# Segment sums of a graph network: sums of one chunk instead of two, a wait for every fourth unit, and border copies inside the loop

## The chip, the core and the metric

The kernel runs on one NeuronCore of a Trainium2 chip. The metric is the device time of one execution in microseconds (us). Names in the profile: PE is TensorE (PEld its weight loads), DVE VectorE, ACT ScalarE, POOL GpSimd, SP the engine whose queue issues plain DMAs; "DVEq" and the like are an engine's own register and control instructions.

## The reference, cut to what matters

A network of four layers on a graph with 3125 nodes of 256 features and 100,000 edges. Two of its layers hold a segment sum, which is where the change lies. With `src` and `dst` the ends of the edges:

```
layer 1:  index = src * 7 + edge_type            (21875 segments)
          mean  = segment_sum(x[dst], index) / max(count, 1)
          out   = mean.reshape(n, -1) @ weights
layer 2:  h     = x @ W
          norm  = dinv[src] * edge_weight * dinv[dst]
          out   = segment_sum(h[src] * norm, dst) + bias
```

In the kernel both have become the same thing: for each edge a row of 256 numbers is fetched from a table in memory (in layer 1 the features are multiplied with the 7 weight matrices first, so that a table row belongs to a node and an edge type), is weighted, and is added to the row of the node that the edge belongs to.

## The kernel before, in words

**The order of the edges.** Two sorts at the start of the kernel (`order_by_dst`, `order_by_src`) put the 100,000 edges in the order of the node that they are summed into. The sorted edges are cut into chunks of 128 (`P`), one edge per partition; a chunk is one column of the tensors `node`, `row` (which table row to fetch) and `w` (the weight). There are 782 chunks (`MAIN_S`). The nodes are cut into 25 tiles of 125 (`R`, `TILES`).

**The pass of sums** is `build_sums`, called by `layer1` as "sum1" and by `layer2` as "sum2" (lines 3036 and 3060). Three engines run their own loops over units of `G` = 4 chunks:

- GpSimd issues one indirect DMA per chunk (a gather of 128 table rows of 1 KB, line 661) into one of `LANES_S` = 9 row buffers. From unit 9 on it waits before each unit until the matmuls of the unit 9 earlier are done (semaphore `summed`, line 653).
- DVE makes one-hot matrices (line 675): for each chunk a 128 x 125 matrix with the weight of an edge in the column of its node within the tile. There are 10 buffers for them. Six units later (`BEHIND`) it adds the sums of a unit to the accumulator `acc` in SBUF (lines 678 to 686). Which of the 25 tiles a sum goes to is known only at run time: line 680 loads the tile's number into a register for each add. Each add waits for the one before it (`added`).
- PE multiplies one-hot by rows (line 711), and leaves the sums in 16 PSUM slots (`SLOTS_S`). It waits for the one-hots, for the gathers of the unit, and for the adds that free the slots (lines 706 to 709).

**Sums of two chunks.** Before the change, PE accumulates `HALF_S` = 2 consecutive chunks into one PSUM slot, and DVE adds the slot once, to one tile. So a unit has 2 adds, 16 slots hold 8 units, and a pass has 415 adds.

**Chunks at the border of two tiles.** A group of chunks that is summed together goes to the tile of its first edge. Where a tile begins inside a group, its first edges would be lost; so for each of the 24 inner borders the group is repeated at the end of the list, this time with the later tile (`EXTRA_S` = 24 x 2 = 48 chunks, 830 in all, 208 units). An edge whose node lies outside the tile that its group is added to gets a one-hot row of zeros.

**Preparation.** `prepare_sums` (line 594) runs on DVE before the loop. It copies `node` and `w`, lets PE spread the first node of each group over all partitions, works out the tile of each group, counts how many groups lie before each border, and then takes 24 turns (lines 620 to 625), each with an index load and three copies of two columns (node, weight, table row) to the end of the list. Line 627 subtracts the tile's first node from all nodes, and line 669 clears `acc`. Only then do the one-hots begin. GpSimd's loop starts at once, and fetches the first 36 chunks meanwhile.

**Other lines that the prediction names.** In the second sort, PE transposes the keys (line 222), and ACT and DVE move the result on (lines 240 and 280), while GpSimd gathers small records (line 568).

The heart of the loops before:

```python
                    if u >= LANES_S:
                        pool.wait_ge(s["summed"], u - LANES_S + 1)
...
                for n in range(SUM_UNITS + BEHIND):
                    if n < SUM_UNITS:
                        make_hot(n)
                    if n >= BEHIND:
                        add(n - BEHIND)
```

Of the kernel before, what the change touches and what calls it, by code (L numbers as in the profile page):

```python
# [7 lines left out]
I32 = mybir.dt.int32  # L8
ALU = mybir.AluOpType
# [4 lines left out]
R = 125  # L14
TILES = NODES // R
CHUNKS = EDGES // R
G = 4
# [7 lines left out]
P = 128  # L25
ROWS_A = 1024
SORTED = P * ROWS_A
CHUNKS_S = 784
# [2 lines left out]
COLS_S = UNITS_S * G  # L31
BIG = 200000.0
LANES_S = 9
HALF_S = 2
MAIN_S = 782
EXTRA_S = (TILES - 1) * HALF_S
SUM_COLS = MAIN_S + EXTRA_S
SUM_UNITS = -(-SUM_COLS // G)
SUMS_S = SUM_COLS // HALF_S
HOTS_S = 10  # L40
SLOTS_S = 16
BEHIND = 6
HOTS = 4
REC = 4
REC_LANES = 8
# [41 lines left out]
@contextmanager  # L87
def phase(nc, tag, *names):

    sems = {n: nc.alloc_semaphore(f"{tag}_{n}") for n in names}  # L90
    yield sems
    nc.clear_and_free_semaphores(list(sems.values()))
    nc.all_engine_barrier()
# [7 lines left out]
def col_of(ap, n):  # L101

    return ap.unsqueeze(2).to_broadcast([ap.shape[0], ap.shape[1], n])
# [487 lines left out]
            own(v.tensor_copy(o["row"][:], o["record"][:, :, 0]))  # L591


def prepare_sums(nc, c, dve, pe_done, to_pe, own, b, node, tile_of, row, w):

    v = nc.vector
    main, extra = slice(0, MAIN_S), slice(MAIN_S, SUM_COLS)
    halves, extras = slice(0, MAIN_S // HALF_S), slice(MAIN_S // HALF_S, SUMS_S)
    if tile_of is None:
        own(v.tensor_copy(b["node"][:, main], node[:, main]))  # L600
    else:
        own(v.tensor_copy(b["tile"][:, 0:UNITS_1], tile_of[:, 0:UNITS_1]))
        own(v.scalar_tensor_tensor(b["node"][:, 0:CHUNKS_S].rearrange("p (u g) -> p u g", g=G), col_of(b["tile"][:, 0:UNITS_1], G), float(R), node[:, 0:CHUNKS_S].rearrange("p (u g) -> p u g", g=G), ALU.mult, ALU.add))
    own(v.tensor_copy(b["w"][:, main], w[:, main]))
    v.tensor_copy(b["tile"][:, extras], c["iota"][:, 1:TILES]).then_inc(to_pe, 1)
    dve.wait_ge(pe_done, 1)
    own(v.tensor_scalar(b["tile"][:, halves], b["first_p"][:, 0:MAIN_S // HALF_S], -62.0, 1.0 / R, ALU.add, ALU.mult))
    own(v.tensor_scalar(b["tile"][:, halves], b["tile"][:, halves], 8388608.0 * 1.5, -8388608.0 * 1.5, ALU.add, ALU.add))
    own(v.tensor_scalar(b["less"], b["tile"][0:R, halves], c["part"][0:R], 0.5, ALU.subtract, ALU.is_lt))
    own(v.tensor_reduce(b["cnt"][:], b["less"], AX, ALU.add))  # L610
    own(v.tensor_scalar(b["none"][:], b["cnt"][:], 0.5, 1.0e5, ALU.is_lt, ALU.mult))
    own(v.tensor_scalar(b["cnt"][:], b["cnt"][:], -1.0, 0.0, ALU.add, ALU.max))
    own(v.tensor_scalar(b["spread"][:, 0, :], c["ident"][0:R, 0:TILES - 1], b["cnt"][:], float(HALF_S), ALU.mult, ALU.mult))
    v.tensor_scalar(b["spread"][:, 1, :], c["ident"][0:R, 0:TILES - 1], b["none"][:], None, ALU.mult).then_inc(to_pe, 1)
    own(v.tensor_copy(b["tile_i"][:], b["tile"][:]))
    own(v.tensor_scalar(b["tile"][:], b["tile"][:], float(R), None, ALU.mult))
    dve.wait_ge(pe_done, 2)
    own(v.tensor_copy(b["again"][:], b["again_p"][:, 0, :]))
    own(v.tensor_tensor(b["tile"][:, extras], b["tile"][:, extras], b["again_p"][:, 1, :], ALU.add))
    for k in range(TILES - 1):  # L620
        at = dve.value_load(b["again"][0:1, k:k + 1], min_val=0, max_val=MAIN_S - HALF_S)
        to = MAIN_S + k * HALF_S
        v.tensor_copy(b["node"][:, to:to + HALF_S], b["node"][:, bass.ds(at, HALF_S)])
        v.tensor_copy(b["w"][:, to:to + HALF_S], b["w"][:, bass.ds(at, HALF_S)])
        last = v.tensor_copy(b["row"][:, to - MAIN_S:to - MAIN_S + HALF_S], row[:, bass.ds(at, HALF_S)])
    own(last)
    own(v.tensor_tensor(b["node"][:].rearrange("p (u g) -> p u g", g=HALF_S), b["node"][:].rearrange("p (u g) -> p u g", g=HALF_S), col_of(b["tile"][:], HALF_S), ALU.subtract))


def build_sums(nc, c, tag, table, node, tile_of, row, w, acc):  # L630
# [5 lines left out]
    with ExitStack() as ctx:  # L636
        sb = lambda n, sh, d=F32: ctx.enter_context(nc.sbuf_tensor(f"{tag}_{n}", sh, d))
        rows = [sb(f"rows{l}", [P, G, D]) for l in range(LANES_S)]
        hot = [sb(f"hot{l}", [P, G, R]) for l in range(HOTS_S)]
        b = {"node": sb("node", [P, SUM_COLS]), "w": sb("w", [P, SUM_COLS]), "row": sb("row", [P, EXTRA_S], I32), "tile": sb("tile", [P, SUMS_S]),  # L640
             "tile_i": sb("tile_i", [P, SUMS_S], I32), "less": acc[:].rearrange("p t d -> p (t d)")[:, 0:MAIN_S // HALF_S], "cnt": sb("cnt", [R, 1]), "none": sb("none", [R, 1]),
             "spread": sb("spread", [R, 2, TILES - 1]), "again": sb("again", [P, TILES - 1], I32)}
        sums = ctx.enter_context(nc.psum_tensor(f"{tag}_sum", [P, SLOTS_S, D], F32))
        slot = lambda h: sums[0:R, h % SLOTS_S, :]
        halves = MAIN_S // HALF_S
        b["first_p"], b["again_p"] = sums[:, 0:4, :].rearrange("p s d -> p (s d)"), sums[:, 4, 0:2 * (TILES - 1)].rearrange("p (k t) -> p k t", k=2)
        with phase(nc, tag, "ready", "firsts", "cleared", "chain", "hot", "added", "summed", *[f"rows_in{l}" for l in range(LANES_S)]) as s, nc.Block() as block:  # L647
            @block.gpsimd
            def _(pool):
                for u in range(SUM_UNITS):  # L650
                    l = u % LANES_S
                    if u >= LANES_S:
                        pool.wait_ge(s["summed"], u - LANES_S + 1)
                    for k in chunks(u):
                        if k < MAIN_S:
                            at = row[:, k:k + 1]
                        else:
                            if k == MAIN_S:
                                pool.wait_ge(s["cleared"], 1)
                            at = b["row"][:, k - MAIN_S:k - MAIN_S + 1]  # L660
                        nc.gpsimd.indirect_dma_start(rows[l][:, k % G, :], None, table, bass.IndirectOffsetOnAxis(ap=at, axis=0)  # L661
                                                     ).then_inc(s[f"rows_in{l}"], 16)

            @block.vector
            def _(dve):
                v = nc.vector
                own = Chain(dve, s["chain"])
                prepare_sums(nc, c, dve, s["firsts"], s["ready"], own, b, node, tile_of, row, w)
                v.memset(acc[:], 0.0).then_inc(s["cleared"], 1)

                def make_hot(u):
                    if u >= HOTS_S:
                        dve.wait_ge(s["summed"], u - HOTS_S + 1)
                    for k in chunks(u):
                        last = v.tensor_scalar(hot[u % HOTS_S][:, k % G, :], c["iota"][:, 0:R], b["node"][:, k:k + 1], b["w"][:, k:k + 1], ALU.is_equal, ALU.mult)  # L675
                    last.then_inc(s["hot"], 1)

                def add(u):
# [9 lines left out]
                dve.wait_ge(s["cleared"], 1)  # L688
                for n in range(SUM_UNITS + BEHIND):
                    if n < SUM_UNITS:  # L690
                        make_hot(n)
                    if n >= BEHIND:
                        add(n - BEHIND)

# [2746 lines left out]
```

## Time and profile before

| | |
|---|---|
| median of 3 runs | 10107.92 us (10107.76 to 10111.58) |
| the profiled execution, its own time | 10133.58 us |
| its span in the profile | 10131.8 us |
| instructions in the profile | 97631 |
| granted TensorE clock, mean | 0.789 of full speed |
| pass "sum1" (first gather to last add) | 3607.5 to 4822.8 us |
| pass "sum2" | 5353.1 to 6567.1 us |

The profile is of one execution. Rows of the timeline give the start in us from the beginning of the span, the length in us, the engine, the line of the kernel, the operation, its output and inputs, how many instructions of the kind follow each other, and in brackets how long the engine was idle before and what ended that ("issue": nothing that the profile shows; "remote": a semaphore whose last step the profile can't put down to an instruction). In the windows, each engine has its busy time and, in brackets, the number of its instructions that started there. The granted clock is a share of 2.4 GHz, so 0.50 is the lower of the two levels, 1.2 GHz.

### The profile page before, as it was taken

The numbers are of one execution on the slowest core, as the hardware profiler recorded it, in microseconds if no ns is written. First come the engines' busy times: TensorE is split into PE (matmuls) and PEld (weight loads), VectorE is DVE, ScalarE is ACT, GpSimd is POOL, SyncE is SP. The second block draws the span as 40 slices with busy tenths as digits, with TensorE's granted clock in tenths as the row PEclk, the third lists the DMA queues.
The fourth block names the chain that finished last, engine by engine and source line by source line (L and its number), as shares of the span: only waits on it lengthen the run. The fifth ranks groups of instructions, "written<-read, shape, count | busy, mean of one in ns | idle before, by whom it ended". The sixth has DMA issues, their size and how long they took to land. (4 is left out here: it accounts for less than half of the span.)

```text
span 10131.8 us, 97631 instructions
## 1 busy us (share of the span) xinstructions
PE 6172.4 (61%) x27856; PEld 4734.8 (47%) x27856; DVE 5008.2 (49%) x13919; ACT 2035.5 (20%) x5038; POOL 4420.1 (44%) x4312
## 2 busy tenths in 40 slices
PE   0002207999986844444753544453955888887699
PEld 0001106888874533333532333343943777776466
DVE  7645406888874533333343333383123676666533
ACT  0001003444442300000220000022212233333322
POOL 0566775666640046666005666502021576664000
PEclk9998658999997966666766666675977777777799
DMA  1000003333320233333002333302951233332000
GB/s 34 6 2 11 9 2 99 83 83 83 83 68 12 67 94 94 93 92 92 13 17 75 92 94 92 87 0 88 315 181 36 72 85 83 82 82 56 11 13 19
DMA packets 399360, 683.94 MB, mean 68 GB/s; under 512 B 152511, under 2 KB 265896, under 8 KB 398333
## 3 DMA queue, kind: packets, MB, share of 16 engines
q0 software_dynamic: 202048, 467.56, 17.0%
q1 hardware_dynamic: 196788, 210.16, 6.5%
q8 instruction: 234, 3.83, 0.2%
q14 instruction: 290, 2.38, 0.1%
HBM read 618.09 MB, written 59.21 MB: 67 GB/s over the span
## 5 line engine op out<-in xcount | busy, mean ns | idle before, releaser
L727 POOL DMA_INDIRECT att_rows<-el_table,dst_order_row x1520 | 1597.8, 1051 | 920.3 <-issue 387.5
L711 PE MATMUL sum_sum<-sum_rows,sum_hot 128*125 128x256 f32 x3320 | 1111.5, 465 | 1295.4 <-issue 1132.1
L711 PEld LDWEIGHTS sum_sum<-sum_rows,sum_hot 128*125 128x125 f32 x3320 | 762.8, 231 | 1643.7 <-issue 1388.2
L661 POOL DMA_INDIRECT sum_rows<-rel_table,src_order_row x782 | 745.7, 954 | 1009.5 <-ACTq L647 625.7
L661 POOL DMA_INDIRECT sum_rows<-el_table,dst_order_row x782 | 746.6, 955 | 928.7 <-ACTq L647 545.9
L686 DVE TENSOR_TENSOR gnn_acc<-gnn_acc,sum_sum 125x256 f32 x830 | 347.3, 418 | 1533.4 <-remote 632.2
L568 POOL DMA_INDIRECT dst_order_record<-records,dst_order_row x784 | 838.8, 1070 | 594.4 <-PEq L471 297.0
L675 DVE TENSOR_SCALAR sum_hot<-iota,sum_node,sum_w 128x125 f32<-128x125 f32 x1660 | 470.4, 358 | 0.1
L1205 PE MATMUL att_sum<-att_rows,att_hot 128*125 128x265 f32 x1280 | 433.7, 496 | 23.3 <-ACT att_part L1272 17.5
L727 POOL DMA_INDIRECT dst_order_record<-el_table,dst_order_row x240 | 276.5, 1152 | 385.9 <-SPq L1029 240.1
L869 PE MATMUL att_found<-gnn_to_dst,att_hot_t 125*128 x1760 | 437.8, 392 | 4.6 <-ACT att_hot_t L918 3.8
L893 PE MATMUL att_sum<-att_rows,att_hot 128*125 128x261 f32 x1760 | 427.0, 384 | 2.4 <-ACT att_rows L931 2.4
L859 PE MATMUL att_turn_p<-ident,att_hot 128*125 128x128 f32 x880 | 155.5, 300 | 391.5 <-DVE att_hot L737 379.2
L931 ACT ACTIVATE att_rows<-att_rows,att_p 128x257 f32<-128x257 f32 x880 | 375.8, 498 | 0.0
L1205 PEld LDWEIGHTS att_sum<-att_rows,att_hot 128*125 128x125 f32 x1280 | 299.1, 246 | 103.0 <-issue 34.8
L869 PEld LDWEIGHTS att_found<-gnn_to_dst,att_hot_t 125*128 125x128 f32 x1760 | 319.7, 192 | 40.1 <-issue 5.3
L1170 PEld LDWEIGHTS att_found<-layer_a_dst,att_hot_t 125*128 125x128 f32 x1760 | 279.0, 228 | 126.0 <-issue 104.8
L893 PEld LDWEIGHTS att_sum<-att_rows,att_hot 128*125 128x125 f32 x1760 | 314.2, 188 | 47.8 <-ACT att_rows L931 2.5
L813 DVE CUSTOM_DVE_ANT_0 att_high<-att_high,att_att 128x256 f32<-128x256 f32 x880 | 319.9, 418 | 0.0
L859 PEld LDWEIGHTS att_turn_p<-ident,att_hot 128*125 128x125 f32 x880 | 113.9, 188 | 433.4 <-DVE att_hot L737 431.4
L1170 PE MATMUL att_found<-layer_a_dst,att_hot_t 125*128 x1760 | 255.2, 268 | 92.5 <-ACT att_hot_t L1231 46.9
L222 PE MATMUL src_order_turned<-ident,src_order_keys 128*128 128x128 f32 x112 | 27.6, 428 | 416.2 <-DVE src_order_keys L253 361.1
(785 smaller groups left out, 12726.9 us busy)
## 6 DMA issues: line engine op xcount, KB each, us to landing
block_w<-in_L_ffn_W_dram SPq DMA_DIRECT2D x112, 512.0 KB
block_w<-in_L_ffn_W_dram SPq DMA_DIRECT2D x56, 1024.0 KB
att_rows<-el_table,dst_order_row POOLq DMA_INDIRECT x1520
rel_table<-open_st SPq DMA_DIRECT2D x25, 784.0 KB
dst_order_record<-records,dst_order_row POOLq DMA_INDIRECT x784
sum_rows<-rel_table,src_order_row POOLq DMA_INDIRECT x782
sum_rows<-el_table,dst_order_row POOLq DMA_INDIRECT x782
pairs<-zeros SPq DMA_DIRECT2D x1, 7168.0 KB
```

Source lines behind the costliest of these rows:

```text
L568: nc.gpsimd.indirect_dma_start(o["record"][:, k, :], None, o["records"], bass.IndirectOffsetOnAxis(ap=o["row"][:, k:k + 1], axis=0)).then_ ...
L661: nc.gpsimd.indirect_dma_start(rows[l][:, k % G, :], None, table, bass.IndirectOffsetOnAxis(ap=at, axis=0)).then_inc(s[f"rows_in{l}"], 16)
L675: last = v.tensor_scalar(hot[u % HOTS_S][:, k % G, :], c["iota"][:, 0:R], b["node"][:, k:k + 1], b["w"][:, k:k + 1], ALU.is_equal, ALU.mult)
L686: v.tensor_tensor(to, to, slot(h), ALU.add).then_inc(s["added"], 1)
L711: last = nc.tensor.matmul(slot(k // HALF_S), hot[u % HOTS_S][:, k % G, :], rows[l][:, k % G, :], start=(k % HALF_S == 0), stop=(k % HALF_S ...
L727: nc.gpsimd.indirect_dma_start(rows[l][:, g, 0:width], None, table, bass.IndirectOffsetOnAxis(ap=o["row"][:, k:k + 1], axis=0)).then_inc(s ...
L813: last = v.tensor_tensor_reduce(high[:, g, :], high[:, g, :], att[:], 0.8, 0.0, ALU.mult, ALU.add, score[u % 2][:, g:g + 1])
L869: last = t.matmul(found[:, g, :], hot_t[u % TURNED][:, g * P:(g + 1) * P], nodes_of_unit(to_dst, tile), start=True, stop=True)
L893: last = t.matmul(sums[u % 2][:, 0:S], hot[u % HOTS][:, g, :], rows[u % LANES_A][:, g, :], start=(g == 0), stop=(g == G - 1))
L931: last = a.activation(own_rows[:, g, 0:D + 1], own_rows[:, g, 0:D + 1], ACT.Copy, scale=p[u % 2][:, g:g + 1])
L1170: done = t.matmul(found[u % 2][:, g, 0:H], hot_t[u % 2][:, g * P:(g + 1) * P], nodes_of_unit(to_dst, tile), start=True, stop=True)
L1205: done = t.matmul(sums[u % SUMS_B][:, 0:W + 1], hot[u % HOTS_B][:, g, :], rows[u % LANES_B][:, g, :], start=(g == 0), stop=(g == G - 1))
```

## The change

`HALF_S` becomes 1: each chunk is its own sum, in its own PSUM slot, with its own add. A repeated border group is then one chunk (24 instead of 48 in all; 806 chunks, 202 units, the last of two chunks), 16 slots hold 4 units, and a pass has 806 adds. `TOLD_S` = 4 is new: GpSimd waits on `summed` only before every fourth unit, and then for as many sums as the next four units need. The 24 turns leave `prepare_sums` and become `repeat_border`, called once in each of the units 40 to 63 of DVE's loop (`BORDERS_S`); a new semaphore `borders` tells GpSimd and DVE's own loop when they are done, which is asked for before the first repeated chunk. The weights of the main chunks are no longer copied, and the node within the tile gets a tensor of its own (`rel`).

```diff
-HALF_S = 2
+HALF_S = 1
+TOLD_S = 4
+BORDERS_S = 40
...
-    own(v.tensor_copy(b["w"][:, main], w[:, main]))
...
-    for k in range(TILES - 1):
-        at = dve.value_load(b["again"][0:1, k:k + 1], min_val=0, max_val=MAIN_S - HALF_S)
-        to = MAIN_S + k * HALF_S
-        v.tensor_copy(b["node"][:, to:to + HALF_S], b["node"][:, bass.ds(at, HALF_S)])
-        v.tensor_copy(b["w"][:, to:to + HALF_S], b["w"][:, bass.ds(at, HALF_S)])
-        last = v.tensor_copy(b["row"][:, to - MAIN_S:to - MAIN_S + HALF_S], row[:, bass.ds(at, HALF_S)])
-    own(last)
-    own(v.tensor_tensor(b["node"][:].rearrange("p (u g) -> p u g", g=HALF_S), b["node"][:].rearrange("p (u g) -> p u g", g=HALF_S), col_of(b["tile"][:], HALF_S), ALU.subtract))
+    by_half = lambda ap: ap.rearrange("p (u g) -> p u g", g=HALF_S)
+    own(v.tensor_tensor(by_half(b["rel"][:, main]), by_half(b["node"][:, main]), col_of(b["tile"][:, halves], HALF_S), ALU.subtract))
+
+def repeat_border(nc, dve, b, k, row, w):
+    v = nc.vector
+    at = dve.value_load(b["again"][0:1, k:k + 1], min_val=0, max_val=MAIN_S - HALF_S)
+    to = MAIN_S + k * HALF_S
+    v.tensor_scalar(b["rel"][:, to:to + HALF_S], b["node"][:, bass.ds(at, HALF_S)], b["tile"][:, MAIN_S // HALF_S + k:MAIN_S // HALF_S + k + 1], None, ALU.subtract)
+    v.tensor_copy(b["w"][:, to - MAIN_S:to - MAIN_S + HALF_S], w[:, bass.ds(at, HALF_S)])
+    return v.tensor_copy(b["row"][:, to - MAIN_S:to - MAIN_S + HALF_S], row[:, bass.ds(at, HALF_S)])
...
-                    if u >= LANES_S:
-                        pool.wait_ge(s["summed"], u - LANES_S + 1)
+                    ahead = min(u + TOLD_S, SUM_UNITS) - LANES_S
+                    if u % TOLD_S == 0 and ahead > 0:
+                        pool.wait_ge(s["summed"], ahead)
...
-                                pool.wait_ge(s["cleared"], 1)
+                                pool.wait_ge(s["borders"], TILES - 1)
...
-                        last = v.tensor_scalar(hot[u % HOTS_S][:, k % G, :], c["iota"][:, 0:R], b["node"][:, k:k + 1], b["w"][:, k:k + 1], ALU.is_equal, ALU.mult)
+                        last = v.tensor_scalar(hot[u % HOTS_S][:, k % G, :], c["iota"][:, 0:R], b["rel"][:, k:k + 1], w[:, k:k + 1] if k < MAIN_S else b["w"][:, k - MAIN_S:k - MAIN_S + 1], ALU.is_equal, ALU.mult)
...
                     if n < SUM_UNITS:
+                        if n * G <= MAIN_S < n * G + G:
+                            dve.wait_ge(s["borders"], TILES - 1)
                         make_hot(n)
+                    if 0 <= n - BORDERS_S < TILES - 1:
+                        repeat_border(nc, dve, b, n - BORDERS_S, row, w).then_inc(s["borders"], 1)
```

## Rows read from the trace of the kernel before

**Rows 1.** Costliest groups of instructions (page): lines 711, 661, 686 and 675, whole execution.

```profile
L711 PE MATMUL sum_sum<-sum_rows,sum_hot 128*125 128x256 f32 x3320 | 1111.5, 465 | 1295.4 <-issue 1132.1
...
L661 POOL DMA_INDIRECT sum_rows<-rel_table,src_order_row x782 | 745.7, 954 | 1009.5 <-ACTq L647 625.7
...
L686 DVE TENSOR_TENSOR gnn_acc<-gnn_acc,sum_sum 125x256 f32 x830 | 347.3, 418 | 1533.4 <-remote 632.2
...
L675 DVE TENSOR_SCALAR sum_hot<-iota,sum_node,sum_w 128x125 f32<-128x125 f32 x1660 | 470.4, 358 | 0.1
```

**Rows 2.** Timeline of the first pass's opening: start, length, engine, line [idle before].

```profile
3607.53 0.95 POOL L661 DMA_INDIRECT sum_rows<-rel_table,src_order_row  x1 [625.65 <-ACTq L647]
...
3647.49 0.17 DVE L623 COPY sum_node<-sum_node 128x2 f32 x1 [5.43 <-issue]
...
3655.20 0.17 DVE L623 COPY sum_node<-sum_node 128x2 f32 x1 [4.70 <-issue]
...
3659.08 0.17 DVE L623 COPY sum_node<-sum_node 128x2 f32 x1 [0.56 <-issue]
...
3660.01 0.17 DVE L623 COPY sum_node<-sum_node 128x2 f32 x1 [0.56 <-issue]
...
3677.14 7.22 DVE L675 TENSOR_SCALAR sum_hot<-iota,sum_node,sum_w 128x125 f32<-128x125 f32 x28
...
3681.98 0.97 POOL L661 DMA_INDIRECT sum_rows<-rel_table,src_order_row  x1 [29.48 <-PE sum_sum L711]
```

**Rows 3.** Timeline: one-hots at full speed, last gather, adds of the tail.

```profile
3685.17 1.10 DVE L675 TENSOR_SCALAR sum_hot<-iota,sum_node,sum_w 128x125 f32<-128x125 f32 x4
...
3687.09 1.10 DVE L675 TENSOR_SCALAR sum_hot<-iota,sum_node,sum_w 128x125 f32<-128x125 f32 x4
...
4806.17 0.95 POOL L661 DMA_INDIRECT sum_rows<-rel_table,sum_row  x1 [0.30 <-issue]
...
4814.44 0.42 DVE L686 TENSOR_TENSOR gnn_acc<-gnn_acc,sum_sum 125x256 f32 x1 [0.41 <-DVE gnn_acc L686]
4815.20 0.42 DVE L686 TENSOR_TENSOR gnn_acc<-gnn_acc,sum_sum 125x256 f32 x1 [0.34 <-DVE gnn_acc L686]
4816.03 0.42 DVE L686 TENSOR_TENSOR gnn_acc<-gnn_acc,sum_sum 125x256 f32 x1 [0.41 <-DVE gnn_acc L686]
...
4822.40 0.42 DVE L686 TENSOR_TENSOR gnn_acc<-gnn_acc,sum_sum 125x256 f32 x1 [0.41 <-DVE gnn_acc L686]
```

**Rows 4.** Windows, both main stretches: length, busy us (count) by engine, clock, DMA.

```profile
3682.00:4807.10 1125.10, 544.09 (x1617) 370.03 (x1615) 365.95 (x1204) 0.00 (x0) 757.15 (x794) 0.64 0.32 93
5427.60:6551.80 1124.20, 540.79 (x1626) 371.89 (x1624) 365.48 (x1208) 0.00 (x0) 757.27 (x794) 0.64 0.32 93
```

**Rows 5.** Timeline of GpSimd over one cycle from rest to rest.

```profile
3954.66 0.94 POOL L661 DMA_INDIRECT sum_rows<-rel_table,src_order_row  x1 [4.79 <-remote]
3955.91 0.94 POOL L661 DMA_INDIRECT sum_rows<-rel_table,src_order_row  x1 [0.30 <-issue]
...
3994.34 0.94 POOL L661 DMA_INDIRECT sum_rows<-rel_table,src_order_row  x1 [4.73 <-remote]
```

**Rows 6.** List of waits, first pass: engine, line, releaser, us, times, longest.

```profile
POOL sum_rows L661 <- remote: 139.3, 43, 4.9
```

**Rows 7.** Windows, same cycle: the stretch after a rest, and the next.

```profile
3954.66:3965.46 10.80, 10.80 (x44) 8.98 (x43) 8.81 (x30) 0.00 (x0) 8.36 (x9) 0.86 0.33 92
3965.46:3990.50 25.04, 6.39 (x12) 2.82 (x11) 3.89 (x12) 0.00 (x0) 18.36 (x20) 0.55 0.36 105
```

**Rows 8.** Line 680, first pass: count, ns minimum/median/maximum.

```profile
L680 DVEq TENSOR_LOAD <-sum_tile_i x415: 3/301/1396, 3681.3 to 4821.6; - x139
...
L680 DVEq SEQ_ASSERT  x415: 2/23/1386, 3681.9 to 4822.2; - x139
```

**Rows 9.** Timeline of PE and DVE at one turn of the sort beside gathers.

```profile
578.26 1.97 PE L222 MATMUL src_order_turned<-ident,src_order_keys 128*128 128x128 f32 x8 [21.69 <-issue]
...
590.61 0.42 DVE L280 COPY src_order_keys<-src_order_turned 128x256 f32<-128x256 f32 x1 [12.41 <-remote]
```

More of the change, by code:

```diff
@@ L591, in _, with prepare_sums @@
             own(v.tensor_copy(o["row"][:], o["record"][:, :, 0]))
-def prepare_sums(nc, c, dve, pe_done, to_pe, own, b, node, tile_of, row, w):
+def prepare_sums(nc, c, dve, pe_done, to_pe, own, b, node, tile_of):
     v = nc.vector
@@ L639, in build_sums @@
         hot = [sb(f"hot{l}", [P, G, R]) for l in range(HOTS_S)]
-        b = {"node": sb("node", [P, SUM_COLS]), "w": sb("w", [P, SUM_COLS]), "row": sb("row", [P, EXTRA_S], I32), "tile": sb("tile", [P, SUMS_S]),
+        b = {"node": sb("node", [P, CHUNKS_S]), "rel": sb("rel", [P, SUM_COLS]), "w": sb("w", [P, EXTRA_S]), "row": sb("row", [P, EXTRA_S], I32), "tile": sb("tile", [P, SUMS_S]),
              "tile_i": sb("tile_i", [P, SUMS_S], I32), "less": acc[:].rearrange("p t d -> p (t d)")[:, 0:MAIN_S // HALF_S], "cnt": sb("cnt", [R, 1]), "none": sb("none", [R, 1]),
@@ L646, in build_sums @@
         b["first_p"], b["again_p"] = sums[:, 0:4, :].rearrange("p s d -> p (s d)"), sums[:, 4, 0:2 * (TILES - 1)].rearrange("p (k t) -> p k t", k=2)
-        with phase(nc, tag, "ready", "firsts", "cleared", "chain", "hot", "added", "summed", *[f"rows_in{l}" for l in range(LANES_S)]) as s, nc.Block() as block:
+        with phase(nc, tag, "ready", "firsts", "cleared", "borders", "chain", "hot", "added", "summed", *[f"rows_in{l}" for l in range(LANES_S)]) as s, nc.Block() as block:
             @block.gpsimd
@@ L667, in _ @@
                 own = Chain(dve, s["chain"])
-                prepare_sums(nc, c, dve, s["firsts"], s["ready"], own, b, node, tile_of, row, w)
+                prepare_sums(nc, c, dve, s["firsts"], s["ready"], own, b, node, tile_of)
                 v.memset(acc[:], 0.0).then_inc(s["cleared"], 1)
```

## The prediction

> **What bounds the kernel now.** I read the page's table of costly groups first, to find the change's lines. The two passes of `build_sums` hold the gathers of L661, the matmuls of L711, the adds of L686 and the one-hots of L675 [rows 1]. In both passes GpSimd has most of the work by time, and no other engine is near full; which wait ends last had to be read inside a pass.
>
> So next came the timeline of the first pass. It starts its gathers at 3607.53 and ends with the last add at 4822.40 (+0.42) [rows 2, 3], 1215.3 us; the second, with 794 gathers after its first wait too, takes the same in its main stretch [rows 4], and I count everything twice. The pass has three parts. **Opening**: 36 gathers go out, then GpSimd waits 29.48 us for a first sum, since DVE is still copying repeated chunks (L623 to L625, 24 turns) and clearing `acc`, up to the first one-hots at 3677.14 [rows 2]. That part ends at 3681.98, after 74.4 us. **Main stretch**: 794 gathers in 1125.1 us, 1.417 us each [rows 4]. **Tail**: 15.7 us after 4807.1.
>
> A gather goes out every 1.25 us when nothing stops it (3954.66 to 3955.91) [rows 5]. The rest of the 1.417 us is rests: GpSimd waits 43 times, 139.3 us in the first pass, for what the list of waits calls "remote" [rows 6]; that is the wait for `summed`. A typical one is 4.79 us long, and the next comes 28 gathers later, 3954.66 to 3994.34, 39.7 us [rows 5].
>
> Why PE is late is seen in the stretches of that cycle [rows 7]. For 10.8 us after a rest PE runs 44 matmul records (8 are a unit: 5.5 units). For the next 25.0 us, while gathers go on undisturbed, it runs 12 (1.5 units), at a granted clock of 0.55, near its 1.2 GHz level, and mostly idle at "issue". DVE falls from 30 records to 12. DVE's register instructions show the same: `TENSOR_LOAD` takes 301 ns as a rule and up to 1396, `SEQ_ASSERT` 23 and up to 1386 [rows 8]. The repeat copies in the opening show it with no PE work about: a turn takes 0.94 us once gathers have paused (3659.08 to 3660.01), but 7.7 us late among them (3647.49 to 3655.20) [rows 2]. And in the sort, beside gathers, PE's eight transposes end at 580.2, yet ACT and DVE start on them at 590.61 [rows 9]. I read this as: with gathers back to back for some 10 us, instructions and signals of PE and DVE get through slowly, to about an eighth of their pace in those turns, until GpSimd rests. Then **the number of instructions per gather sets how often GpSimd must rest**.
>
> **The change, part by part (per pass).**
>
> *Fewer chunks.* 806 gathers instead of 830, 202 units instead of 208: 24 times 1.25 is 30 us off, and 24 pairs of matmul records. The other counts below are of 202 units.
>
> *Opening.* The 24 turns leave; `w` is no longer copied, but the label steps run over 782 columns, not 391. DVE reaches the one-hots near 3625 instead of 3677.14 [rows 2]. GpSimd now asks only at every fourth unit, for the sums up to five units back. The first question that can fail stands before gather 32, 40.0 us after the start, and needs three sums. PE will have started some 20 us before, inside a slow stretch at 1.5 units in 25 us, so I expect a rest like the others, 4.5 us: 44.5 us in all, for 32 gathers, instead of 74.4 for 36. Bounds: 40.0 (no rest) and 69 (the old wait whole).
>
> *Twice the adds.* An add is five instructions on DVE: an index load, three register instructions (two of these four kinds are in [rows 8]) and the add. A unit has now 16 PE records, 4 one-hots and 2 adds, 30 instructions; it will have 4 adds, 40. At full speed a unit takes DVE 1.92 us (one-hots at 3685.17 and 3687.09), and each further add 0.80 us (tail: 4814.44, 4815.20, 4816.03) [rows 3]; so 1.92 + 2 x 0.80 = 3.52 us. That is under the 5.00 us of four gathers, so without slow stretches it would be hidden. But the fast stretch of 10.8 us now holds 3.1 units, not 5.5. PE can't run ahead of it far: 16 slots are 4 units of single chunks, where they were 8.
>
> *The wait at every fourth unit.* Behind it stand 16 gathers, 20.0 us. Between two questions DVE and PE get through 3.1 units in 10.8 us, and 9.2 us of slow stretch at 1.5 units in 25 us, times 30/40: 0.4. That is 3.5 of the 4 units needed. So nearly every question finds the sums late, and GpSimd rests each time as long as it rests now, 4.5 us (4.79 less the usual 0.30); in a rest engines run at full speed, which makes up the half unit. The price of a gather is then (20.0 + 4.5)/16 = 1.531 us. Bounds: today's 1.417, if more instructions cost nothing, and 1.417 x 40/30 = 1.89, if all of today's time scaled with them. I take 1.531, nearer the lower end, because rests of this length are what the rows show, and the added instructions fall partly in fast stretches. 774 gathers x 1.531 = 1185.0 us, instead of 1125.1.
>
> The Trainium skill's page "Runtime: NRT & Kernel Launch", section "Instruction fetch mechanics", says that fetching instructions is hidden, because engines issue more slowly than the fetch refills. By that, more instructions would cost no more than their own time, and the sum would use 1.417; the register rows differ, with 23 ns growing to 1386, whatever the cause.
>
> *Repeat copies in the loop.* 24 units get a turn each (an index load and three copies with their register instructions), 0.94 us at full speed, 22.6 us. DVE has 1.5 us a unit to spare in fast stretches, which hides a turn, and none in slow ones: I take half, 11 us; bounds 0 and 30. The wait for them before gather 782 costs nothing, since the last is made at unit 63.
>
> *Tail.* The adds stand 6 units behind; 12 more of them at 0.80 us: 15.7 + 9.6 = 25.3 us; bounds 15 and 30.
>
> **Sum.** 44.5 + 1185.0 + 11 + 25.3 = 1265.8 us, against 1215.3: +50.5 us a pass, +101 us for both. The profiled execution took 10133.6 us (span 10131.8); it would take 10235. The median of the runs shown is 25.7 us lower, 10107.9: so **10209 us**.
>
> **The rivals.**
>
> *A: the instructions cost nothing, and it is faster.* Rests keep their share per gather, because slow stretches depend only on how long gathers have run, and DVE's adds fit beside them. For it: DVE is busy only 0.33 of the stretch [rows 4], and a longer rest for four units clears more at a time. Against it: 5.5 units in the fast stretch at DVE's present pace of 1.92 us. Per pass: 44.5 + 774 x 1.417 + 0 + 17 = 1158, 57 us less; both 114 less: 9994 us. It decides where the rest after 16 gathers is under 3.5 us (a gather at 1.466 us makes the sum 1215).
>
> *B: the time of the main stretch scales with the instructions.* A gather at 1.89 us: 44.5 + 1462.9 + 22.6 + 25.3 = 1555 us a pass, 340 more; both, 10788 us. For it: both engines are held to a common rate in slow stretches. Against it: a rest every 20.0 us comes before the slowest part of a slow stretch. A middle price of 1.65 gives 1358 a pass and 10393.
>
> *C: it cancels.* What the opening and the 24 gathers give back is eaten by rests of some 3.5 us, the turns and the tail: 10108.
>
> The Trainium skill's section on instruction fetch (same page) would have it A's way, at A's 9994 us, as far as fetching is the cause.
>
> **Chances.** The forecast with B's milder half, slower: 0.62, of which full B 0.05. A: 0.28. C: 0.10. A measurement can tell about 0.2% from no change here, 20 us; so faster 0.28, within 0.2% 0.10, slower 0.62. The likeliest case's own range is 10150 to 10410 (prices of 1.49 to 1.65 for a gather). The range that holds 8 in 10 takes in A's time: 9990 to 10410; left out are full B and an A with fewer rests than today.
>
> **What would show it.** Right: gathers still 1.25 us apart, rests after every 16 gathers (or 32, with twice the length), 2 to 4 us a unit of DVE in fast stretches, first rest before gather 32 and short; 806 adds a pass; a main stretch over 1150 us. Wrong: rests as rare as today or rarer with the adds doubled, a main stretch under 1125 us, or register instructions no longer stretched. If the opening still waits some 29 us, that step is wrong.

## The result, and the profile after

The changed kernel took 10236.65 us (median of 4 runs, 10222.75 to 10257.17) beside 10109.75 us for the kernel before (median of 4): a ratio of 1.0114, 95% interval 1.0093 to 1.0136. It is slower, as forecast (10209), by 127 us where 101 had been worked out.

The costliest groups of instructions of the changed kernel (its page) answer to [rows 1]:

```profile
L721 PE MATMUL sum_sum<-sum_rows,sum_hot 128*125 128x256 f32 x3224 | 1105.8, 506 | 1408.2 <-issue 1407.5
...
L692 DVE TENSOR_TENSOR gnn_acc<-gnn_acc,sum_sum 125x256 f32 x1612 | 676.8, 420 | 1417.5 <-issue 1114.3
L667 POOL DMA_INDIRECT sum_rows<-rel_table,src_order_row x782 | 742.4, 949 | 1086.1 <-ACTq L652 628.1
```

The adds doubled (1612 for 830), their length stayed (420 ns for 418). Busy time says little; the price is in GpSimd's idle time. The first pass in the timeline: first gather, end of the opening, last gather, first and last add behind it (start, length, engine, line, idle time before and what ended it):

```profile
3608.47 0.94 POOL L667 DMA_INDIRECT sum_rows<-rel_table,src_order_row  x1 [628.10 <-ACTq L652]
...
3653.31 0.94 POOL L667 DMA_INDIRECT sum_rows<-rel_table,src_order_row  x1 [4.86 <-remote]
...
4850.69 0.95 POOL L667 DMA_INDIRECT sum_rows<-rel_table,sum_row  x1 [0.30 <-issue]
4855.28 0.42 DVE L692 TENSOR_TENSOR gnn_acc<-gnn_acc,sum_sum 125x256 f32 x1 [4.82 <-remote]
...
4885.16 0.42 DVE L692 TENSOR_TENSOR gnn_acc<-gnn_acc,sum_sum 125x256 f32 x1 [0.34 <-DVE gnn_acc L692]
```

So the opening takes 44.8 us (before: 74.4, with 4 gathers more [rows 2]), the main stretch 1198.3 us for 774 gathers (1125.1 for 794 [rows 4]), the tail 33.9 us (15.7 [rows 3]): 1277.1 us a pass against 1215.3. The second pass, 5415.92 to 6690.04, takes 1274.1. Together the two are 122 us longer than before. The profiled spans differ by 100 us only (10231.9 and 10131.8), because the unchanged stages behind the second pass took 23 us less in this execution than in the profiled one of before, which lay 24 us above its median; the medians differ by the 122 and a few us.

The list of waits of GpSimd in the first pass (releaser, us in total, times, longest) answers to [rows 6]:

```profile
POOL sum_rows L667 <- PE sum_sum L721: 203.4, 31, 13.8
POOL sum_rows L667 <- remote: 43.5, 16, 4.9
```

That is 47 rests in 806 gathers, 246.9 us, or 232.8 less the usual 0.30 of each. Before, the 43 waits by "remote" were 139.3 us [rows 6]. The rests come at the question, every 16 gathers. Five of them in the timeline:

```profile
4010.82 0.94 POOL L667 DMA_INDIRECT sum_rows<-rel_table,src_order_row  x1 [7.94 <-PE sum_sum L721]
...
4033.79 0.94 POOL L667 DMA_INDIRECT sum_rows<-rel_table,src_order_row  x1 [3.22 <-PE sum_sum L721]
...
4059.47 0.94 POOL L667 DMA_INDIRECT sum_rows<-rel_table,src_order_row  x1 [5.91 <-PE sum_sum L721]
...
4291.87 0.94 POOL L667 DMA_INDIRECT sum_rows<-rel_table,src_order_row  x1 [1.60 <-remote]
...
4325.19 0.94 POOL L667 DMA_INDIRECT sum_rows<-rel_table,src_order_row  x1 [13.47 <-PE sum_sum L721]
```

4010.82 to 4033.79 is 22.97 us: 16 gathers of 1.25 us and a rest of 2.92 over the usual 0.30. The last two rows show the other kind: after a rest of only 1.60 us (1.30 over the usual) the next question waited 13.47 us. The windows of the cycle from 4033.79, the stretch after its rest and the stretch from there into the next rest, and then the window behind the short rest (length, busy us and count of PE, PE's weight loads, DVE, ACT, GpSimd; granted clock, DMA share, GB/s):

```profile
4033.79:4042.90 9.11, 5.66 (x16) 4.01 (x16) 6.45 (x21) 0.00 (x0) 6.98 (x8) 0.69 0.29 86
4042.90:4056.00 13.10, 3.35 (x11) 2.40 (x10) 3.43 (x12) 0.00 (x0) 8.22 (x9) 0.63 0.34 100
...
4291.87:4301.00 9.13, 3.48 (x8) 2.47 (x8) 2.61 (x8) 0.00 (x0) 6.99 (x8) 0.69 0.30 87
```

DVE does 21 records in 9 us, then 12 in 13 us: the two paces of [rows 7] are there again. Behind the short rest it does 8 in 9 us, so that rest did not end the slow stretch. The pass has five rests of at most 1.9 us over the usual, and each is followed, at the next question, by one of 9.9 to 13.5 us over it. The register instructions of the adds are stretched as in [rows 8] (minimum, median, maximum in ns):

```profile
L686 DVEq TENSOR_LOAD <-sum_tile_i x806: 1/300/1396, 3629.8 to 4884.4; - x162
...
L686 DVEq SEQ_ASSERT  x806: 1/23/1397, 3630.4 to 4885.0; - x162
```

### The profile page after: what moved, and what is told of

Its sections match the earlier page's. It is cut to its first block and busy times, and to the rows that moved or that the text cites. A ratio compares the mean times of both kernels' runs of the same rounds, so it can differ in the third digit from the quotient of the medians.

```text
span 10231.9 us, 101237 instructions
## 1 busy us (share of the span) xinstructions
PE 6163.9 (60%) x27764; PEld 4744.4 (46%) x27764; DVE 5318.4 (52%) x14651; ACT 2034.0 (20%) x5038; POOL 4372.8 (43%) x4264
## 5 line engine op out<-in xcount | busy, mean ns | idle before, releaser
L692 DVE TENSOR_TENSOR gnn_acc<-gnn_acc,sum_sum 125x256 f32 x1612 | 676.8, 420 | 1417.5 <-issue 1114.3
L888 PE MATMUL att_spread_p<-ident,att_score 128*125 128x128 f32 x1760 | 251.9, 286 | 43.4 <-issue 26.4
```

The costliest lines, as they stand in the source:

```text
L692: v.tensor_tensor(to, to, slot(h), ALU.add).then_inc(s["added"], 1)
```

## Experiments

Twelve kernels ran, in four groups, each group on one chip beside the kernel before; ratios are to that. On the chip of the first group the kernel before took 10157.6 us, elsewhere 10098 to 10118, so ratios are compared and not microseconds. "A gather" below is 700 us divided by the gathers that GpSimd started between 4000 and 4700 us of the profile, a stretch of the first pass that lies in all of them; "DVE" is the instructions of DVE per unit counted there, register instructions and waits included. The theories: **I**, the number of instructions that DVE and PE must get through decides how often GpSimd rests; **W**, the question at every fourth unit does; **P** and **T**, the adds themselves or DVE's time do.

| kernel | ratio (95% interval) | a gather, us | DVE |
|---|---|---|---|
| before | 1 | 1.414 | 15 |
| changed | 1.0114 (1.0093 to 1.0136) | 1.549 | 25 |
| told1: changed, question at every unit | 1.0012 (0.9997 to 1.0028) | 1.458 | 26 |
| b_told4: before, question at every fourth unit | 1.0003 (0.9989 to 1.0016) | 1.423 | 15 |
| pairs: changed, a sum over two chunks again | 0.9949 (0.9932 to 0.9965) | 1.423 | 15 |
| fixed: changed, no tile index | 0.9867 (0.9849 to 0.9885) | 1.420 | 9 |
| long: fixed, and 0.96 us more of DVE a unit | 0.9895 (0.9873 to 0.9917) | 1.426 | 10 |
| multi: changed, one index load a unit | 0.9888 (0.9869 to 0.9908) | 1.423 | 14 |
| paced: multi, one clearing a gather | 0.9894 (0.9868 to 0.9920) | 1.431 | 14 |
| multi_p3: multi, three clearings | 0.9897 (0.9869 to 0.9924) | 1.437 | 14 |
| multi_p5: multi, five clearings | 0.9917 (0.9897 to 0.9937) | 1.449 | 14 |
| after_p4: changed, four clearings | 0.9909 (0.9889 to 0.9928) | 1.446 | 25 |
| half_rows: multi, 64 rows a gather | 0.9920 (0.9894 to 0.9946) | 1.426 | 14 |
| half_width: multi, 128 columns a gather | 0.9902 (0.9880 to 0.9924) | 1.429 | 14 |

### The question alone, and with the doubled adds

told1, on the changed kernel:

```diff
-TOLD_S = 4
+TOLD_S = 1
```

> The changed kernel with GpSimd asking at every unit again (for the sums nine units back), the rest of the change kept. Theory I (the instructions of DVE per gather set the rests): the doubled adds stay, so rests stay frequent, but a rest need not wait for four units at once. Working with the fast and slow paces of the prediction a rest of 4.5 us comes every 20 gathers instead of every 16, 1.475 us a gather instead of 1.531: some 85 us less than the changed kernel in both passes, about 10150 us, still slower than before. Rival W (the coarse question is what costs): the price goes back to 1.417 us, both passes 150 us shorter, about 10085 us, faster than before. If nothing moves (10236), the question's place has no part in it at all.

b_told4, on the kernel before:

```diff
-                    if u >= LANES_S:
-                        pool.wait_ge(s["summed"], u - LANES_S + 1)
+                    ahead = min(u + 4, SUM_UNITS) - LANES_S
+                    if u % 4 == 0 and ahead > 0:
+                        pool.wait_ge(s["summed"], ahead)
```

> The kernel before with one edit: GpSimd asks at every fourth unit only, for four more sums at once. Theory I: a unit keeps 30 instructions; 5.5 units fit into a fast stretch, so four units are always there in time or nearly so, and the time stays within 0.3% of the kernel before (10080 to 10140 us). Rival W: the coarse question makes a rest of 4.5 us at every 16 gathers whatever the adds, 1.53 us a gather, 90 us a pass more, about 10290 us.

The coarse question costs nothing measurable where a unit has 15 instructions of DVE (1.0003), and a full per cent where it has 25 (1.0114 against 1.0012). Rival W, the question alone, falls with b_told4: rests there come at every second question only, 45.6 us apart, although GpSimd asks as seldom as in the changed kernel. Its timeline:

```profile
4043.59 0.95 POOL L662 DMA_INDIRECT sum_rows<-rel_table,src_order_row  x1 [5.56 <-remote]
...
4089.22 0.95 POOL L662 DMA_INDIRECT sum_rows<-rel_table,src_order_row  x1 [5.73 <-remote]
```

32 gathers and 5.4 us are 1.42 us a gather, as much as 28 gathers and 4.5 us [rows 5]. told1 came out between the two: on the chip of the changed kernel its ratio gives 10122 us, where theory I had said 10150 and W 10085, and its price is 1.458, where they had said 1.475 and 1.417. Of the 0.135 us a gather that the change adds (1.549 less 1.414), 0.044 are there with the doubled adds and a question at every unit (told1), and 0.091 come from asking for four units at once on top: the rest at nearly every question says that four units of so many instructions no longer fit between two questions.

### The adds, their instructions and their time

pairs, on the changed kernel (question and repeat copies inside the loop stay):

```diff
-HALF_S = 1
+HALF_S = 2
```

> The changed kernel with a sum over two chunks again (830 gathers and 415 adds a pass), while the question at every fourth unit and the repeat copies inside the loop stay. Theory I: a unit has 30 instructions again, four units fit between two questions, and the price of a gather falls back to 1.42 or less; with the short opening (45 us), turns in the loop of some 26 us and the old tail of 16 us a pass is about 1219 us or less against 1277 of the changed kernel: 10120 us or below. Rival W: rests at every question stay, 1.53 us a gather for 798 gathers, 1299 us a pass, about 10280 us.

fixed, on the changed kernel:

```diff
-                        at = dve.value_load(b["tile_i"][0:1, h:h + 1], min_val=0, max_val=TILES - 1)
-                        to = acc[:, bass.ds(at, 1), :].rearrange("p t d -> p (t d)")
+                        to = acc[:, h * TILES // SUMS_S, :]
```

> The changed kernel with each add going to a tile fixed when the program is built, so the index load and the register instructions of 806 adds a pass are gone, while the adds, their waits and the matmuls stay. It leaves out the choice of the tile by the index, so the sums land in other tiles. Theory I (number of instructions): DVE has some 24 instead of 40 instructions of PE and DVE per unit together to get through, rests become rarer than before the change: price under 1.417 us, at least 90 us a pass less, 10050 us or below. Rival P (the adds themselves and the eight-to-four units of PSUM slots that PE may run ahead): the adds and their order stay, so rests stay as in the changed kernel, about 10236 us.

long, on fixed (one reduction of 958 ns per unit, into a column that nothing reads):

```diff
+PAD = 1
...
                 def add(u):
+                    for j in range(PAD):
+                        if u * PAD + j:
+                            dve.wait_ge(s["padded"], u * PAD + j)
+                        v.tensor_reduce(pad[:, j:j + 1], b["rel"][:, 0:MAIN_S], AX, ALU.add).then_inc(s["padded"], 1)
```

> The kernel with fixed tiles plus one long instruction of DVE per unit (a sum along 782 columns, some 0.9 us, into a column that nothing reads), so that DVE's time at full speed per unit is about that of the changed kernel while its number of instructions is hardly more than with fixed tiles. It leaves out the choice of the tile by the index. Theory I (number of instructions): as with fixed tiles, ratio 0.985 to 0.991. Rival T (DVE's time per unit at full speed, 3.5 us, is what makes the sums late): as the changed kernel, ratio 1.005 to 1.015.

multi, on the changed kernel (four indices by one load, no bounds check):

```diff
-                    for h in range(u * G // HALF_S, ends(u)):
-                        at = dve.value_load(b["tile_i"][0:1, h:h + 1], min_val=0, max_val=TILES - 1)
-                        to = acc[:, bass.ds(at, 1), :].rearrange("p t d -> p (t d)")
+                    first = u * G // HALF_S
+                    _, tiles = nc.values_load_multi_w_load_instructions(b["tile_i"][0:1, first:ends(u)], [mybir.EngineType.DVE], min_val=0, max_val=TILES - 1, skip_runtime_bounds_check_because="tile indices are clamped to 0..TILES-1 by construction")
+                    for h in range(first, ends(u)):
+                        to = acc[:, bass.ds(tiles[h - first], 1), :].rearrange("p t d -> p (t d)")
```

> The changed kernel with the four tile indices of a unit loaded by one instruction of DVE and no bounds check behind each: an add then takes a register instruction and the add itself instead of five instructions; the result stays the same. Theory I (instructions that DVE has to get through): DVE has 13 to 14 instructions a unit instead of 25, about as many as with pairs, so a rest comes every 32 gathers as in the two kernels with few instructions, 1.42 us a gather; opening 45 us, 774 gathers 1099 us, the turns 10 to 26 us, tail 15 us: about 1175 us a pass where the kernel before takes 1215, both 80 us less than before, ratio 0.990 to 0.994. Rival P (the doubled adds and their PSUM slots): as the changed kernel, ratio 1.011.

All four went theory I's way, though fixed, forecast under 1.417 us a gather, stayed at 1.420. fixed and multi keep all 806 adds, the single chunks, the PSUM slots and the coarse question, and lose the whole price: 1.420 and 1.423 us a gather. So rival P is out, and the address work of the adds is what costs, together with the coarse question. Whether it costs by its number of instructions or by their kind (an index load, register instructions and a bounds check for every add) no run parts: none adds instructions of another kind in that number. long shows that it is not DVE's time: with 0.96 us more of DVE per unit and one or two instructions more it stays at 1.426. The window 4000 to 4700 of the changed kernel, then of fixed, then of long (columns as above):

```profile
4000.00:4700.00 700.00, 318.59 (x909) 224.14 (x910) 303.26 (x921) 0.00 (x0) 429.28 (x453) 0.70 0.29 85
```

```profile
4000.00:4700.00 700.00, 309.12 (x972) 224.29 (x970) 319.94 (x968) 0.00 (x0) 466.90 (x494) 0.71 0.32 93
```

```profile
4000.00:4700.00 700.00, 328.81 (x1010) 230.85 (x1011) 442.90 (x1140) 0.00 (x0) 466.37 (x491) 0.75 0.32 92
```

DVE's busy time grows from 303 to 443 us while GpSimd starts 491 gathers instead of 453. multi is 1.1% faster than the kernel before and 2.2% faster than the changed one.

But theory I is not the whole of it either: from 15 instructions (pairs) to 9 (fixed) nothing more is gained. The rests of fixed:

```profile
4204.49 0.94 POOL L667 DMA_INDIRECT sum_rows<-rel_table,src_order_row  x1 [5.80 <-remote]
...
4250.07 0.94 POOL L667 DMA_INDIRECT sum_rows<-rel_table,src_order_row  x1 [5.89 <-remote]
```

45.58 us for 32 gathers, as in b_told4. Every kernel with few instructions stands at 1.41 to 1.43 us a gather, however its rests are cut. Nor are stretched register instructions what holds it there. In fixed none is stretched: between 4000 and 4700 DVE's 121 waits on a semaphore take 21 ns each, and in multi the 121 index loads of that window take 339 to 347 ns. Late is the hand-over from engine to engine. In one cycle of fixed PE ends four units at 4216.07 (4205.96 + 10.11), and DVE, idle for 13.99 us, starts its next adds at 4239.79; counted in order, four adds a unit, they are those of the last of these four units:

```profile
4205.96 10.11 PE L720 MATMUL sum_sum<-sum_rows,sum_hot 128*125 128x256 f32 x32 [7.69 <-issue]
...
4239.79 1.79 DVE L691 TENSOR_TENSOR gnn_acc<-gnn_acc,sum_sum 125x256 f32<-125x256 f32 x4 [13.99 <-issue]
```

The next experiments ask what holds the 1.42 us there.

### Slowing the gathers

paced, multi_p3, multi_p5 (on multi, with one, three and five clearings; paced clears 4 columns at once) and after_p4 (on the changed kernel itself, with four):

```diff
...
+                        if k:
+                            pool.wait_ge(s["paced"], k * PACE)
+                        for j in range(PACE):
+                            pool.memset(pad[:, j:j + 1], 0.0).then_inc(s["paced"], 1)
```

> The kernel with one index load per unit, and one small clearing instruction of GpSimd (4 columns) behind every gather, which stretches the distance between gathers by an estimated 0.1 to 0.3 us. Theory I with the reading that gathers back to back cause the slow stretches: the stretches come later or vanish, rests with them; a gather costs its own distance, 1.35 to 1.55 us, and DVE's register instructions stay at 0.30 us. If they vanish at 1.35 us the pass is 50 us shorter than without the clearing (ratio 0.98); at 1.55 us it is 100 us longer (ratio 1.01) with hardly a rest. Rival S (the slow stretches have to do with PE's and DVE's own work, not with the gathers' density): stretches and rests as without the clearing, and the clearing adds its full time on top, ratio 1.01 to 1.04.

> The kernel with one index load per unit and three small clearing instructions of GpSimd behind each gather. One of them (0.12 us) fitted into the 0.30 us in which GpSimd issues nothing, so three should put the gathers some 1.35 us apart. Theory D (the slow stretches come from gathers issued faster than some rate that the chip keeps up with; every kernel so far with few instructions ended at 1.42 us a gather however its rests were cut): rests shrink so that a gather costs 1.42 us all the same, ratio as without the clearings, 0.989 (0.986 to 0.993). Rival B (slow stretches come after some gathers without a pause, whatever their distance): the rests stay as they are, 0.17 us a gather, on top of 1.35: 1.52 us, ratio 1.004. Rival F (under some distance near 1.3 us they vanish): a gather costs 1.35 us, ratio 0.978.

> The same with five clearings, an estimated 1.55 to 1.6 us between gathers, over the 1.42 us. Theory D: no slow stretch and no rest but the first, register instructions at 0.30 us throughout, a gather costs what its distance is, ratio 1.00 to 1.02. Rival B: rests of 5 us at every 32 gathers on top, 1.72 to 1.77 us a gather, ratio 1.04 to 1.05.

> The changed kernel itself, its adds of five instructions kept, with four clearings behind each gather, an estimated 1.45 to 1.5 us between gathers. Theory D: without slow stretches a unit takes DVE 3.5 us and a gather distance of 5.8 to 6 us a unit hides it, so the rests go and a gather costs 1.45 to 1.5 us instead of 1.548: the kernel becomes faster by slowing the gathers, ratio 1.000 to 1.007 where the changed kernel had 1.011. Rival B, or a theory in which the instructions alone make the sums late: rests of 4.9 us at every 16 gathers stay on top, 1.75 us, ratio 1.04.

The estimates of the distance were wrong in all four: one clearing fits into the 0.30 us behind a gather (1.257 us from gather to gather undisturbed), and three, four and five (multi_p3, after_p4, multi_p5) give only 1.271, 1.299 and 1.324. paced therefore tells nothing of the density, and theory D's forecast for distances over 1.42 us was not put to the test. At the distances that came out rival B (that of these expectations, not the prediction's) has to be priced anew: with its rest of 0.17 us a gather 1.44 us in multi_p3 and 1.49 in multi_p5, with 4.6 us in 16 gathers 1.59 in after_p4. Measured were 1.437, 1.449 and 1.446: multi_p3 parts nothing, the other two speak against B and for D's total near 1.42. And after_p4, the changed kernel with its 25 instructions and its coarse question, is 2% faster than without the clearings, 0.9909 where 1.000 to 1.007 was forecast: 1.446 us a gather, just under the 1.45 to 1.5 that theory D had, and a tail of 7.6 us a pass instead of 33.9, which it had not counted. GpSimd in its timeline:

```profile
3995.55 0.95 POOL L669 DMA_INDIRECT sum_rows<-rel_table,src_order_row  x1 [0.15 <-issue]
3997.59 0.20 POOL L674 MEMSET sum_pad<- 128x1 f32 x4 [1.10 <-remote]
3997.94 0.95 POOL L669 DMA_INDIRECT sum_rows<-rel_table,src_order_row  x1
3999.75 0.20 POOL L674 MEMSET sum_pad<- 128x1 f32 x4 [0.86 <-remote]
```

and in its list of waits, first pass:

```profile
POOL sum_pad L674 <- remote: 106.5, 81, 1.9
```

GpSimd now never rests for the sums. It stops for 1 to 2 us where the signal of its own clearing arrives late. I read this as the delay that holds PE and DVE, which now holds GpSimd too, before a backlog forms. The groups of its first pass show the turn: PE's idle time, 700.0 of 700.3 us at "issue" in the changed kernel's first pass, is now mostly a wait for rows:

```profile
L727 PE MATMUL sum_sum<-sum_rows,sum_hot 128*125 128x256 f32 x1612 | 623.2, 554 | 541.9 <-DMA sum_rows<-rel_table,src_order_row 478.6 <-DVE gnn_acc L698 25.0 <-DMA sum_rows<-rel_table,sum_row 16.5
```

and a tile index takes at most 710 ns, not 1396:

```profile
L692 DVEq TENSOR_LOAD <-sum_tile_i x806: 3/300/710, 3597.6 to 4751.6; - x162
```

Whether the longer distance or the wait for the own signal does it, these runs do not part.

### Rows and bytes of a gather

half_rows and half_width, on multi:

```diff
+HALF_P = 64
...
-nc.gpsimd.indirect_dma_start(rows[l][:, k % G, :], None, table, bass.IndirectOffsetOnAxis(ap=at, axis=0)
+nc.gpsimd.indirect_dma_start(rows[l][0:HALF_P, k % G, :], None, table, bass.IndirectOffsetOnAxis(ap=at, axis=0)
```

```diff
+HALF_D = 128
...
-nc.gpsimd.indirect_dma_start(rows[l][:, k % G, :], None, table, bass.IndirectOffsetOnAxis(ap=at, axis=0)
+nc.gpsimd.indirect_dma_start(rows[l][:, k % G, 0:HALF_D], None, table, bass.IndirectOffsetOnAxis(ap=at, axis=0)
```

In the first the row indices and the matmuls are cut to 64 rows too, in the second the matmuls and adds to 128 columns.

> The kernel with one index load per unit, with each gather fetching 64 rows instead of 128 (the matmuls contract over 64). It leaves out the second half of every chunk's rows, so the sums lack them. The number of gathers, of matmuls and of DVE's instructions stays. If the sustained 1.42 us of a gather is set by the rows that a gather fetches or by their bytes, the slow stretches vanish and a gather costs only GpSimd's own distance, 1.25 us or less: both passes at least 2 x 774 x 0.17 = 260 us shorter, ratio 0.963 or below. If it is set by the number of gathers or of instructions, rests of 5 us at every 32 gathers stay, ratio 0.985 to 0.991.

> The same kernel with gathers of 128 rows again, but of 128 columns instead of 256 (matmuls and adds on 128 columns). It leaves out the other half of the columns. If bytes set the 1.42 us, the slow stretches vanish: ratio 0.963 or below. If the number of rows (a descriptor each) or of instructions sets it, rests stay and a gather costs 1.42 us: ratio 0.980 to 0.990, the matmuls and adds being shorter.

Neither the rows nor the bytes set the 1.42 us: half of either leaves it where it was, though DMA moves 46 GB/s and not 93. Both ratios, 0.9920 and 0.9902, lie just above the ranges forecast for that case (to 0.991 and 0.990), within their intervals. PE's clock does not set it either: in the window from 4000 to 4700 half_rows was granted 0.50, the lower level, and multi 0.72. half_rows says most. Its gathers are 1.208 us apart undisturbed and its rests longer in exchange, and 32 gathers take 45.41 us again:

```profile
4017.68 0.96 POOL L668 DMA_INDIRECT sum_rows<-rel_table,src_order_row  x1 [7.00 <-remote]
...
4063.09 0.90 POOL L668 DMA_INDIRECT sum_rows<-rel_table,src_order_row  x1 [6.95 <-remote]
```

## Why the prediction was right, step by step

**Direction and mechanism** held for this kernel. Rests come after every 16 gathers, or after 32 with a longer one (1.60 and 13.47), as the last part of the prediction had listed; gathers stay 1.25 us apart; the register instructions are stretched. Of the "instructions and signals" that get through slowly, the signals, or what answers to them, are the part that remains without the other: in fixed no register instruction is stretched, and the rests are there all the same.

- **Opening**: 44.5 us forecast, 44.8 measured, with a rest of 4.56 us (4.86 less 0.30). The old wait of 29 us is gone.
- **Main stretch**: 1185.0 us for the gathers and 11 for the turns, 1196.0 in all; measured 1198.3. The price of 1.531 us and the turns have to be taken apart. Six rests in which the 24 turns fell are 7.35 to 7.75 us long over the usual (the first row of the five above, 7.94 less 0.30, is the last of them); the other 40 after the opening are 182.9 us, 4.57 each where 4.5 was forecast. The turns so cost about 6 x 3.0 = 18 us a pass, not 11, within the bounds of 0 to 30. That the rests are 4.5 us "as now" was right only as a mean: it is made of many of 2.7 to 3.0 us, some of 3.2 to 6.4, six of 9.9 to 13.5 and five of at most 1.9. The prediction took this length over from the kernel before and did not work it out, so that the mean came out at 4.57 is in part luck.
- **Tail**: 25.3 us forecast, 33.9 measured. This is the term that was mis-sized most. It counted 12 more adds; 21 more came, 38 adds behind the last gather instead of 17 (the first 3.6 us after it): the gathers ended inside a slow stretch, and a sum for every chunk doubles all that is outstanding, not only the six units.
- **24 gathers fewer** are in both numbers.

Sum: 1277.1 for 1265.8 us in the first pass, 11 us too little, of which the tail is 8.6 and the main stretch 2.3; with 8 us in the second pass that is 20 of the 27 us between 10209 and 10236.65.

**Rival A** (instructions cost nothing) is out for this kernel, 1.549 and not 1.417 us a gather. The rule of the Trainium skill's page "Runtime: NRT & Kernel Launch", section "Instruction fetch mechanics", by which fetching is hidden, is not contradicted by that: nothing here shows that the delay is one of fetching. The trace points away from it: between 4000 and 4700 us of the changed kernel 278 of DVE's register and control instructions took over 600 ns, while the two DMA queues that the profile calls "instruction" moved 34 packets for all engines together, none longer than 1.2 us. **Rival B** is out as well: the time does not scale with the instructions, since with a question at every unit 26 instead of 15 of them cost 3% a gather (1.458), and with the gathers held back none that can be told from 14 (1.446 and 1.437 to 1.449).

One reason that the prediction gave was too simple. "The number of instructions per gather sets how often GpSimd must rest" fits the step from 15 instructions of DVE a unit to 25 in these kernels, and not the one from 9 to 15; where between 15 and 25 it begins, and whether the number or the kind does it, is open. With 15 or fewer the rests keep gathers at 1.42 us on the mean, and they were there before the change, at 1.414. What the change did was to fall out of that rate.

**What the parts were worth.** pairs and b_told4 differ by the place of the repeat copies (and a shorter preparation): 0.54% by their times, 55 us. In their profiles the two passes differ by only 27.5 us (2416.4 for 2443.9): the opening is 29 us shorter in each pass (45.3 us for 74.6), and the loop with the turns in it takes about half of that back. Another 23 us of the profiles lie ahead of the first pass, in code that the change leaves alone, where executions differ by up to 37 us. So about 0.3% is shown to be the loop's. The question is worth nothing with few instructions and costs 1% with many. The single chunks save 24 gathers a pass but double the adds; with a cheap add (multi against pairs, 0.9888 for 0.9949) they gain 0.6%, with the dear one they lose 1.7% (1.0114 for 0.9949); in the two passes of the profiles that is 82 us gained and 135 lost. multi keeps all three parts and beats both kernels.

## What to carry to other kernels

When an engine looks half idle and its idle time is put down to "issue", look inside a cycle: if it alternates between two paces, count its instructions per unit of the other engine's work, register instructions included, before counting its busy time. A change that cuts transfers by splitting work into more, smaller operations pays for each operation's address work; load several indices at once and drop the checks that the construction makes needless, and the split may pay after all. Ask for work in coarse steps only if a whole step's work fits between two questions.

## What the runs showed that was not expected

- A gather costs 1.41 to 1.45 us on the mean in twelve of the fourteen kernels, at distances of 1.21 to 1.32 us between two of them undisturbed, at 46 or 93 GB/s, at 9 to 25 instructions of DVE a unit, at a granted clock of 0.50 to 0.75 in that window. So the price goes with the gather and not with its rows or bytes. The Trainium skill's page "DMA: Bandwidth & Descriptors", section "Why a DMA increments its semaphore by 16 and not by 1", says that for a transfer issued by GpSimd all 16 DMA engines post a signal whatever its shape. Such signals would be the same number in half_rows and half_width; no run here changed them, so this stays a guess, and the cause of the 1.42 us is open.
- Slowing an engine made the program faster: after_p4 has 3224 more GpSimd instructions a pass than the changed kernel and takes 2% less time.
- In the changed kernel a rest has to be long enough. One of 1.30 us over the usual left PE and DVE slow, and the next was 13.2; the same came behind all five that were at most 1.9. Directly behind a rest of 2.7 us and more none was over 6.4, the six of the turns left out.
- The price of a gather is the same in kernels whose register instructions are stretched (up to 1396 ns in b_told4) and in fixed and multi, where in the same window none is. So stretched register instructions are not what sets that price.
